# Causal attention inside a two-layer tower: groups of 256 queries instead of 384, two heads to a unit, the mask added by TensorE, value weights of 32 columns per head

### What does this kernel compute?

```python
q = (h @ wq.T).reshape(Bx, Tx, NH, HD).transpose(0, 2, 1, 3)
k = (h @ wk.T).reshape(Bx, Tx, NKV, HD).transpose(0, 2, 1, 3)
v = (h @ wv.T).reshape(Bx, Tx, NKV, HD).transpose(0, 2, 1, 3)
q = q * cos + _rotate_half(q) * sin
k = k * cos + _rotate_half(k) * sin
k = jnp.repeat(k, NREP, axis=1)
v = jnp.repeat(v, NREP, axis=1)
scores = jnp.einsum('bhtd,bhsd->bhts', q, k) / jnp.sqrt(jnp.float32(HD))
causal = jnp.tril(jnp.ones((Tx, Tx), dtype=bool))
scores = jnp.where(causal[None, None], scores, jnp.float32(-1e+30))
att = jax.nn.softmax(scores, axis=-1)
y = jnp.einsum('bhts,bhsd->bhtd', att, v).transpose(0, 2, 1, 3).reshape(Bx, Tx, Cx)
x = x + y @ wo.T
```

### What does the change do?

Queries are taken in 17 groups of 256 per batch; the last holds only the tile with the one real token, and of it the exponentials and the value products take 16 queries. A unit now is two heads of the same half of the rows, side by side in one PSUM bank (2 x 256 columns): two matmuls make it, and one reduction or one exponential reads it. There are 1,156 `mx` and 1,220 `qk` units. Within a unit the matmuls of the two streams are sent alternately. At the causal edge a further matmul (the identity against a triangle of -2^40 in bf16) adds the mask in PSUM; VectorE's masking form and GpSimd's zeroing are gone, and with them the wait of `pv`. The value weights have 32 columns per head (16 values, a one, 15 repeated values) and lie in another arena. The exponentials rotate through 4 slots of a key tile, the copied maxima have two buffers, and the leads of the schedule are new. The other stages keep their code.

```diff
-        VB = A3[:, 0:TT * NKV * (HD + 1)].rearrange("p (t h n) -> p t h n", h=NKV, n=HD + 1)
+        VB = A5[:, TOK:].bitcast(F32).rearrange("p (t h n) -> p t h n", h=NKV, n=32)
...
-        negw = late([P, GW])
-        MXB = late([P, 2, UN, NG])
-        mB = late([P, UN])
-        mstr = late([P, 2, UN, 2], F16)
-        MT = late([2 * NH, GW], F16)
+        tri = late([P, 2, P])
+        tri16 = late([P, 2, P], BF16)
+        QW = 2 * P
+        NQ = -(-NT // 2)
+        UQ = 2 * NH
...
-        PB = A0[:, 0:2 * UN * GW].bitcast(F32).rearrange("p (k n) -> p k n", k=UN)
-        masked = A2[:, 0:2 * UN * GW].bitcast(F32).rearrange("p (k n) -> p k n", k=UN)
...
+        SLOTS = 4
+        PB = A0[:, 0:2 * SLOTS * NH * QW].bitcast(F32).rearrange("p (s k n) -> p s k n", s=SLOTS, k=NH)
...
-        b_mr = sem("b_maximum_rows")
-
-        order = [(0, g) for g in range(NG)] + [(1, g) for g in reversed(range(NG))]
-
-        before = [UN * sum(g + 1 for _, g in order[:i]) for i in range(GT + 1)]
-        UNITS = before[GT]
-        KT = UNITS // NH
-        group_of = [i for i in range(GT) for _ in range(before[i + 1] - before[i])]
+        b_mr = [sem("b_maximum_rows_%d" % k) for k in range(2)]
+
+        order = [(0, g) for g in range(NQ)] + [(1, g) for g in reversed(range(NQ))]
+        GB = len(order)
...
+
+        q_tiles = lambda g: min(2, NT - 2 * g)
+        q_cols = lambda g: QW if q_tiles(g) == 2 else 16
+        running = lambda counts: [sum(counts[:i]) for i in range(len(counts) + 1)]
+        e_before = running([2 * (2 * g + q_tiles(g)) for _, g in order])
+        m_before = running([2 * (g + 1) * q_tiles(g) for _, g in order])
+        EU, MU = e_before[GB], m_before[GB]
+        group_of_e = [i for i in range(GB) for _ in range(e_before[i + 1] - e_before[i])]
+        group_of_m = [i for i in range(GB) for _ in range(m_before[i + 1] - m_before[i])]
 
...
-        ahead = paced(0.40, 0.47, 10.0)
-        turned_at = [min(before[m + 1] + 3, UNITS) for m in range(GT)]
-        exps_before_turn = [sum(a < turned_at[m] for a in ahead) for m in range(GT)]
-        FIN = 11
-        maxima_before_fin = [ahead[before[i + 1] + FIN] if i + 1 < GT else UNITS for i in range(GT)]
+        ahead = paced(0.50, 0.60, 12.0)
+        TURN, FIN, KEEP, PVL = 6, 7, 1, 4
+        turned_at = [min(m_before[m + 1] + TURN, MU) for m in range(GB)]
+        exps_before_turn = [sum(a < turned_at[m] for a in ahead) for m in range(GB)]
+        maxima_before_fin = [ahead[e_before[i + 1] + FIN] if e_before[i + 1] + FIN < EU else MU for i in range(GB)]
         half = lambda y, n: slice(y * D, y * D + n)
 
...
-            def qk(n):
-                i = group_of[n]
+
+            def qk(n, p):
+                i = group_of_e[n]
                 b, g = order[i]
-                j, p, y = (n - before[i]) // NH, n // 2 % 2, n % 2
-                lo = max(j - g * TPG, 0) * P
-                if n >= 3:
+                j, y = (n - e_before[i]) // 2, n % 2
+                lo, hi = max(j - 2 * g, 0) * P, q_cols(g)
+                q0 = b * NP + g * QW
+                if p == 0 and n >= 3:
                     pe.wait_ge(b_ex, n - 2)
-                nc.tensor.matmul(PS[:, n % 3, lo:GW], KB[half(y, KR), b * NP + j * P:b * NP + (j + 1) * P],
-                                 QB[half(y, KR), p, (b * NG + g) * GW + lo:(b * NG + g + 1) * GW], start=True, stop=True).then_inc(b_s2, 1)
-
-            def mx(n):
-                m = group_of[n]
+                edge = j >= 2 * g
+                ins = nc.tensor.matmul(PS[:, n % 3, p * QW + lo:p * QW + hi], KB[half(y, KR), b * NP + j * P:b * NP + (j + 1) * P],
+                                       QB[half(y, KR), p, q0 + lo:q0 + hi], start=True, stop=not edge, skip_group_check=True)
+                if edge:
+                    w = min(hi - lo, P)
+                    ins = nc.tensor.matmul(PS[:, n % 3, p * QW + lo:p * QW + lo + w], ident16[:, :], tri16[:, 1, 0:w],
+                                           start=False, stop=True, skip_group_check=True)
+                if p == 1:
+                    ins.then_inc(b_s2, 1)
+
+            def mx(n, p):
+                m = group_of_m[n]
                 b, g = order[m]
-                jj, k = (n - before[m]) // UN, n % UN
-                a, p, y = k // NH, k // 2 % 2, k % 2
-                w = GW if jj < g else (a + 1) * P
-                at = ((b * NG + g) * TPG + a) * P
-                if n >= 3:
+                r = n - m_before[m]
+                kb, a, y = r // (2 * q_tiles(g)), r // 2 % q_tiles(g), n % 2
+                edge = kb == g
+                w = (a + 1) * P if edge else QW
+                at, k0 = b * NP + g * QW + a * P, b * NP + kb * QW
+                if p == 0 and n >= 3:
                     pe.wait_ge(b_s1f, n - 2)
-                nc.tensor.matmul(PS[:, 3 + n % 3, 0:w], QB[half(y, KP), p, at:at + P],
-                                 KB[half(y, KP), b * NP + jj * GW:b * NP + jj * GW + w], start=True, stop=True).then_inc(b_s1, 1)
+                ins = nc.tensor.matmul(PS[:, 3 + n % 3, p * QW:p * QW + w], QB[half(y, KP), p, at:at + P], KB[half(y, KP), k0:k0 + w],
+                                       start=True, stop=not edge, skip_group_check=True)
+                if edge:
+                    ins = nc.tensor.matmul(PS[:, 3 + n % 3, p * QW + a * P:p * QW + w], ident16[:, :], tri16[:, 0, :],
+                                           start=False, stop=True, skip_group_check=True)
+                if p == 1:
+                    ins.then_inc(b_s1, 1)
 
...
             def pv(t):
-                i = group_of[t * NH]
+                i = group_of_e[2 * t]
                 b, g = order[i]
-                j = t - before[i] // NH
-                u, lo = j % TPG, max(j - g * TPG, 0) * P
-                pe.wait_ge(b_ex, (t + 1) * NH)
-                if j >= g * TPG:
-                    pe.wait_ge(b_sel, i * UN + NH * (u + 1))
+                j = t - e_before[i] // 2
+                lo, hi = max(j - 2 * g, 0) * P, q_cols(g)
+                pe.wait_ge(b_ex, 2 * t + 2)
                 if j == 0 and i:
                     pe.wait_ge(b_ot, i)
                 for k in range(NH):
-                    h, y = 2 * (k % 2) + k // 2, k % 2
-                    ins = nc.tensor.matmul(PS[32 * h:32 * h + HD + 1, 6, lo:GW], VB[:, b * NT + j, y, :], PB[:, NH * u + k, lo:GW],
+                    ins = nc.tensor.matmul(PS[32 * k:32 * k + 32, 6, lo:hi], VB[:, b * NT + j, k // 2, :], PB[:, t % SLOTS, k, lo:hi],
                                            start=(j == 0), stop=True, skip_group_check=True)
                 ins.then_inc(b_pv, 1)
+
+            shared = [(0, 0)]
...
+
             next_pv = 0
-            for n in range(UNITS):
-                i = group_of[n]
-                maxima(ahead[n])
-                if n == before[i]:
-                    pe.wait_ge(b_mr, 64 * (i + 1))
-                qk(n)
-                if next_pv * NH + (9 if diagonal(next_pv) else 7) == n:
+            for n in range(EU):
+                i = group_of_e[n]
+                maxima(ahead[n] - 1)
+                if n == e_before[i]:
+                    pe.wait_ge(b_mr[i % 2], 64 * (i // 2 + 1))
+                paired = maxima_sent[0] < ahead[n]
+                for p in range(2):
+                    qk(n, p)
+                    if paired:
+                        mx(maxima_sent[0], p)
+                if paired:
+                    maxima_sent[0] += 1
+                    maxima_done(maxima_sent[0])
+                if n >= 2 * next_pv + (PVL + 2 if 2 * next_pv in e_before else PVL):
                     pv(next_pv)
                     next_pv += 1
-                if i and n == before[i] + FIN:
-                    fin(i - 1)
-            for t in range(next_pv, KT):
+                for j in range(GB):
+                    if n == e_before[j + 1] + FIN:
+                        fin(j)
+            for t in range(next_pv, EU // 2):
                 pv(t)
-            fin(GT - 1)
...
             def exp(n):
-                i = group_of[n]
-                k, t = n % UN, n // NH
+                i = group_of_e[n]
+                g = order[i][1]
+                j, y, t = (n - e_before[i]) // 2, n % 2, n // 2
+                lo, hi = max(j - 2 * g, 0) * P, q_cols(g)
                 act.wait_ge(b_s2, n + 1)
-                if n % NH == 0 and t >= TPG:
-                    act.wait_ge(b_pv, t - TPG + 1)
-                c = k // NH * P if n - before[i] >= order[i][1] * UN else 0
-                nc.scalar.activation(PB[:, k, c:GW], PS[:, n % 3, c:GW], ACT.Exp, scale=1.0 / SS).then_inc(b_ex, 1)
+                if y == 0 and t >= SLOTS:
+                    act.wait_ge(b_pv, t - SLOTS + 1)
+                s_ = PS[:, n % 3, :].rearrange("p (h n) -> p h n", h=2)
+                nc.scalar.activation(PB[:, t % SLOTS, 2 * y:2 * y + 2, lo:hi], s_[:, :, lo:hi], ACT.Exp, scale=1.0 / SS).then_inc(b_ex, 1)
 
...
```

(195 more changed lines are left out.)

12 lines of the change are left out of this document (2 added, 10 removed).

### What did one profiled run look like?

How to read it: one execution, slowest core, us unless ns; L and a number is a source line. 1 busy time by engine, 2 the same in 40 slices (tenths; PEclk the granted TensorE clock), 3 DMA queues, 4 the chain that set the end, 5 groups by cost and what they waited for, 6 DMA issues and landing times.

```text
span 3414.5 us, 53936 instructions
## 1 busy us (share of the span) xinstructions
PE 2616.8 (77%) x15908; PEld 1071.5 (31%) x15908; DVE 2075.4 (61%) x4295; ACT 1481.5 (43%) x3130; POOL 569.1 (17%) x867
## 2 busy tenths in 40 slices
PE   5379999999999488888888988884599996644160
PEld 1134444444443322222222222233244442322150
DVE  7755555555553777777877777616666667783014
ACT  3235454444445545565566667643233333212020
POOL 5201111111111000000000000038300000221526
PEclk9579999999999767888888889755699997665585
DMA  1100000000000000000000000000000000000213
GB/s 42 50 0 0 0 0 0 0 0 0 0 0 0 38 1 1 1 1 1 1 1 1 1 1 1 1 22 9 1 0 0 0 0 24 0 0 7 44 37 44
DMA packets 49139, 28.52 MB, mean 8 GB/s; under 512 B 43758, under 2 KB 45388, under 8 KB 48620
## 3 DMA queue, kind: packets, MB, share of 16 engines
q1 hardware_dynamic: 43996, 20.39, 2.4%
q0 software_dynamic: 5008, 6.40, 1.1%
HBM read 15.60 MB, written 12.13 MB: 8 GB/s over the span
## 4 chain that ended last, share of the span: by engine, by line
PE 65%; DVE 14%; issue 8%; POOL 6%; ACT 5%; DMA 1%; SPq 1%; DVEq 0%; POOLq 0%; ACTq 0%; PEldq 0%
PE PS L636 10%; PE PS L1910 8%; PE PS L1893 8%; PE PS L621 7%; PE PS L1901 7%; PE PS L609 5%; PE PS L1020 4%; PE PS L1025 3%; DVE A L809 3%; PE PS L1038 3%; ACT A L722 3%; POOL A L2059 2%; POOL XN L1645 2%; POOL expert_rows L1639 2%; PE PS L1795 1%
## 5 line engine op out<-in xcount | busy, mean ns | idle before, releaser
L722 ACT ACTIVATE A<-PS 128x384 f32<-128x384 f32 (+2 forms) x1584 | 630.4, 477 | 377.8 <-PE PS L609 376.4
L809 DVE TENSOR_REDUCE A<-PS 128x1 f32<-128x384 f32 x1320 | 648.4, 549 | 173.4 <-PE PS L621 167.9
L2210 DVE TENSOR_REDUCE A<-PS 128x384 f32 x726 | 393.0, 556 | 364.0 <-PE PS L1901 333.6
L2025 ACT ACTIVATE A<-PS,A 128x384 f32<-128x384 f32 x726 | 410.5, 581 | 353.7 <-PE PS L1893 336.1
L621 PE MATMUL PS<-A 48*128 48x384 f16 (+2 forms) x1584 | 455.7, 373 | 40.3 <-DVE A L809 28.4
L609 PE MATMUL PS<-A 50*128 50x384 f16 (+2 forms) x1584 | 427.4, 359 | 43.7 <-ACT A L722 41.0
L636 PE MATMUL PS<-A 128*17 128x384 f32 (+2 forms) x3168 | 375.4, 552 | 16.3 <-ACT OT L734 16.3
L1901 PE MATMUL PS<-A 128*128 (+1 forms) x1452 | 365.6, 338 | 9.1 <-DVE A L2210 6.5
L1893 PE MATMUL PS<-A 128*128 (+1 forms) x1452 | 364.1, 338 | 3.8 <-ACT A L2025 3.8
L1910 PE MATMUL PS<-A 128*64 128x384 f32 x1452 | 295.5, 503 | 0.0
L2066 POOL TENSOR_TENSOR A<-XN,valid 128x192 f32 (+1 forms) x242 | 122.2, 509 | 883.5 <-PE PS L1910 770.4
(11 more groups left out here) (367 smaller groups left out, 2752.5 us busy)
## 6 DMA issues: line engine op xcount, KB each, us to landing
expert_rows<-zeros POOLq DMA_DIRECT2D x1, 3072.0 KB, 10.6
A<-expert_rows SPq DMA_DIRECT2D x4, 768.0 KB, 9.3
expert_outputs<-A SPq DMA_DIRECT2D x8, 320.0 KB
tokens_scratch<-A SPq DMA_DIRECT2D x1, 2048.0 KB, 6.3
H<-tokens_scratch SPq DMA_DIRECT2D x2, 992.0 KB
A<-in_xpad SPq DMA_DIRECT2D x1, 1584.0 KB, 9.0
A<-A SPq DMA_DIRECT2D x88, 1.5 KB
A<-in_f_w SPq DMA_DIRECT2D x2, 704.0 KB, 5.1
```

The source lines that it names most:

```text
L722: nc.scalar.activation(PB[:, k, c:GW], PS[:, n % 3, c:GW], ACT.Exp, scale=1.0 / SS).then_inc(b_ex, 1)
L809: ins = nc.vector.tensor_reduce(MXB[:, m % 2, k, jj:jj + 1], PS[:, 3 + n % 3, 0:GW], AX.X, ALU.max)
L2025: nc.scalar.activation(PT[:, k, :], PS[:, k % 3, 0:GW], ACT.Exp, scale=msc[:, 3:4]).then_inc(a_ex, 1)
L2210: nc.vector.tensor_reduce(MX[:, u, bass.ds(jj, 1)], PS[:, 3 + u, 0:GW], AX.X, ALU.max).then_inc(a_s1f, 1)
```

### How fast was the old version?

| | before |
|---|---|
| time, median of 3 runs | 3413.68 us (3410.17 to 3415.89) |
| the profiled execution's own time / its span | 3416.39 us / 3414.5 us |
| busy over the span: TensorE, VectorE, ScalarE, GpSimd | 2616.8, 2075.4, 1481.5, 569.1 us |
| exponentials (line 722): busy, count | 630.4 us, 1,584 |
| row maxima off the edge (line 809): busy, count | 648.4 us, 1,320 |
| row maxima on the edge (line 814): busy, records | 98.5 us, 264 |
| value products (line 636): busy, count | 375.4 us, 3,168 |
| GpSimd's zeroing (line 760): busy, count | 73.9 us, 264 |

### What was expected?

No engine was taken as full in the roughly 1,050 us attention. Rounds fall from 784 to 720 us, bursts and edge waits give some 40 more, turns and masks take back some 10: about 95 us gained, 3,318 us (3,230 to 3,405).

### What happened to the run time?

Run time went up by 4.2%.

The changed kernel takes 3560.25 us (median of 4, 3546.1 to 3573.1) against 3414.69 us: 1.0425 times as long, with a 95% interval of 1.041 to 1.0441. It is slower by about 146 us. The profiled execution took 3556.68 us.

A forecast was written before the change was run, and what follows sets the result against it.

The forecast's parts named there:

- twelve further group turns and the mask's matmuls: Causal attention: the added turns between query groups and TensorE's masking together take back some 10 us of the gain.
- a round (one key tile) of 256 queries: Causal attention: 1.98 us shrinks to about 1.25 us at the high clock; 544 such rounds make 680 us.
- a reduction of 512 columns: VectorE's maxima in causal attention: 0.60 us each; about 1,088 plus 68 half ones make 675 us, against 726 us before.
- the gain in all: Whole kernel, from the causal attention: about 95 us saved, giving 3,318 us.
- The way to the other side: Attention: TensorE, waiting on VectorE, gets low clock in half the rounds; kernel about 3,500 us; chance of slower 0.10.
- scaled the value products by their 256 queries: TensorE's value products per attention round: from 0.84 us to 0.56 us at the high clock, two thirds of the columns.

### Why was the prediction wrong?

**The main cause.** The change makes the causal mask with 528 small matmuls over all 128 rows of TensorE's array, placed between score matmuls that use one half of the rows and otherwise run side by side, one in each half. With the mask left out, the kernel takes 3329.8 us instead of 3560.3 us, which is 82 us faster than the kernel before (3412.1 us in the same runs). With the same matmuls over 64 rows only (half of the triangle left out) it takes 3354.7 us. So 206 of the 230 us are the passage between half and whole height: a mask of 128 columns holds TensorE for 0.16 us at the high clock, and so does a score matmul of 128 columns ahead of it, where with half the height the next matmul follows after 0.06 to 0.07 us. It isn't the columns: with each mask sent twice in a row, the second follows the first after 66 ns, and the next product follows the second after 151 ns. The Trainium skill, TensorEngine Tiling (Array Packing), Key Properties, says that a change of the tiling mode drains TensorE; the trace agrees, with 0.16 us against 0.06 to 0.07 us, though it doesn't show what fills that time.

**The step that failed.** The prediction let twelve further group turns and the mask's matmuls "take back some 10" us. It gave the mask on TensorE no price of its own, and it had no term for what a matmul of the whole height does to its neighbours. The mask alone measured 230 us. Of the 206 us that its full height cost, 141 us are TensorE's time at the masks (220.6 us against 79.3 us, each mask with the matmul ahead of it, at both levels of the clock). No run splits the other 65 us; that the time at the low level was 458 us instead of 736 us would fit them.

**What held.** The prediction gave a round (one key tile) of 256 queries 1.25 us at the high clock; off the causal edge it takes 1.12 us (median). It gave VectorE 0.60 us for a reduction of 512 columns; in the burst of 63 maxima products at the turn of the batches, two to a reduction, it is 18.82 us / 31.5 = 0.60 us. (It worked with 1.04 ns a column, but its two means, 549 and 287 ns for 384 and 128 columns, give 1.02 ns and are of two kinds of instruction; the 0.60 us is the same by either.) It put the gain in all at about 95 us, and without any mask the gain is 82 us. That these two lie close is in part luck: the run without the mask spends 465 us at the low clock, the kernel before 417 us, and it leaves out work that a right result needs.

**The way to the other side.** The prediction named it as TensorE waiting for VectorE and being granted the low clock in half of the rounds, a round then taking about 2.0 us and the kernel about 3,500 us, with a chance of 0.10. At the low clock a round does take 1.98 us (median off the edge), and the time at the low clock went from 417 to 736 us of the attention. But waiting for VectorE isn't all of it: 736 us became 465 us without the mask, 557 us with shorter bursts and 574 us with every mask sent twice. Between two turns there are now 256 queries' rounds instead of 384, so the stretches at the high clock are short, while the recovery after a turn is not, as windows of the changed kernel show (window and length in us, busy time of TensorE, its weight loads, VectorE, ScalarE and GpSimd; third from the end the granted clock):

```profile
1962.50:1993.30 30.80, 30.80 (x377) 13.21 (x376) 24.62 (x42) 26.12 (x49) 0.00 (x0) 1.00 0.01 2
1993.30:2013.70 20.40, 20.02 (x136) 6.19 (x137) 12.33 (x21) 7.98 (x16) 0.00 (x0) 0.50 0.00 1
2013.70:2044.50 30.80, 30.02 (x352) 12.88 (x348) 24.04 (x42) 23.50 (x44) 0.00 (x0) 1.00 0.01 2
2044.50:2064.90 20.40, 20.26 (x148) 6.47 (x146) 11.83 (x21) 9.86 (x19) 0.00 (x0) 0.50 0.00 1
```

A turn from one group of queries to the next begins with masks, and then comes a burst of maxima products in which TensorE is paced by VectorE. The clock falls to 1.2 GHz in either: at 2044.5 us in the burst, but at 1993.3 us still among the masks, 3 us ahead of the first wait for VectorE. With the bursts shortened by the schedule, the kernel took 3481.9 us, 78 us less, and 557 us were at the low clock. So the bursts have a part too, which the prediction's sum had only within the some 10 us of its twelve turns; how large it is by itself isn't shown. What in masks and bursts lets the clock fall stays open.

**What was left out of the sum.** The prediction scaled the value products by their 256 queries and gave the value weights' 32 columns instead of 17 no term. With 17 read, the kernel took 3507.6 us, 53 us less, and a weight load 102 ns instead of 123 ns. But at one level of the clock the value matmuls follow each other only some 2.4 ns sooner, which makes some 10 us (an estimate from the 4,258 pairs that follow each other directly); the rest isn't accounted for by them, and 629 us at the low level instead of 736 us would fit it.

The parts can't be added: every edit that was tried shortened the time at the low clock and the kernel, also the two that add work (every mask twice, 25 us less; the bursts' products twice, 16 us less). Only the mask was shown to be enough by itself to turn the loss into a gain. What stays open is how much of the 78 us is the clock and how much the wait itself, and what the new units would take with the masking left to VectorE and GpSimd, which no run tried.

### What carries over to other kernels?

A small matmul has to be priced by the stretch from its neighbour's start to the next start, and a matmul of the full height among matmuls of half height can cost far more than its columns (here 0.16 us against 0.06 to 0.07 us, twice for each mask). A mask in such a stream should keep the height of its neighbours or go to an engine off the path; for a bias or a transposition no run here shows it, but it is worth measuring. Where a change makes the groups smaller, count the turns, and read the granted clock on both sides of a turn before the work in between is priced at one clock. TensorE's busy share hardly shows the loss: it is 0.98 of the attention with the masks and 0.96 without them. And where every small edit moves the granted clock, also one that adds work, the time that an edit gains isn't yet the price of what it removes.

### What did the runs show of the hardware that was not expected?

- Sending every mask twice made the kernel 25 us faster (3535.3 us against 3560.3 us), with 574 instead of 736 us at the low clock; the second mask costs little, as the first of two is followed after 66 ns at the high clock. Why the clock stayed high for longer isn't shown.
- TensorE is recorded as busy for 20.02 of 20.40 us in a stretch at the low clock (1993.30 to 2013.70), and for 1185.29 of 1206.93 us of the whole attention, which took 223 us less without the masks. The Trainium skill, Trainium Kernel Development and Optimization, Performance Expectations, calls matmul busy time a bad measure of how close a kernel is to its limit; the trace agrees.
